# Earlier high parts and spread value products in the first group, and V's last half projected a step earlier

### What does this kernel compute?

```python
t = (x - mean) * jax.lax.rsqrt(var + EPS)
t = t * gamma[None, :, None, None] + beta[None, :, None, None]
t = t.reshape(B, C, H * W).transpose(0, 2, 1)
kqv = t @ W_kqv.T + b_kqv
q, k, v = jnp.split(kqv, 3, axis=-1)
s = jnp.einsum('bnc,bmc->bnm', q, k) / scale
attn = jax.nn.softmax(s, axis=-1)
o = jnp.einsum('bnm,bmc->bnc', attn, v)
o = o @ W_proj.T + b_proj
return o.transpose(0, 2, 1).reshape(B, C, H, W) + x
```

### What was edited?

For the first group alone the high and low parts come at a lag of six steps rather than seven (ScalarE's and GpSimd's steps 6 to 9), and the 24 value products are spread four a step over steps 10 to 15. Those of all other groups, and all the moves, keep their lags. In the last batch the second half of V is projected in step 5 rather than 6, and its high and low parts are made in step 6.

```diff
@@ -27,6 +27,8 @@
 PV_LAG = SLAB_LAG + GROUP + 1
 TURN_INVERSES_LAG, WRITE_INVERSES_LAG = 5, 6
 OUT_LAG = PV_LAG + GROUP
+FIRST_SLAB_LAG, FIRST_PV_LAG = SLAB_LAG - 1, PV_LAG - 2
+FIRST_STEPS = OUT_LAG - FIRST_PV_LAG
 BLOCK = 32
 BLOCKS = P // BLOCK
 HIGH_STEP, LOW_STEP = 3, 3
@@ -81,6 +83,18 @@
 
     event = lagged(pair, j, lag)
     return None if event and final(event) else event
+
+
+def first_group(event):
+
+    return isinstance(event[0], int) and event == (0, 0)
+
+
+def slab_event(pair, j, a):
+
+    if isinstance(pair, int) and pair == 0 and j < SLAB_LAG + GROUP:
+        return (0, 0) if j == FIRST_SLAB_LAG + a else None
+    return lagged_slab(pair, j, SLAB_LAG + a)
 
 
 def nth_chunk(batch, k):
@@ -401,9 +415,9 @@
             def step(pair, phase, j, first=False, last=False):
                 r = j % TILES
                 for a in range(BLOCKS):
-                    event = lagged_slab(pair, j, SLAB_LAG + a)
+                    event = slab_event(pair, j, a)
                     if event:
-                        slab_low_part(event[0] * PAIR_GROUPS + event[1], event[1] % 2, ring(phase, j, SLAB_LAG + a), a)
+                        slab_low_part(event[0] * PAIR_GROUPS + event[1], event[1] % 2, 0 if first_group(event) else ring(phase, j, SLAB_LAG + a), a)
                 if LOW_STEP <= r < LOW_STEP + BANKS and not (first and j < TILES) and not (last and j >= TILES):
                     parity = 1 - j // TILES
                     x_low_part(pair * 2 + (2 - parity), x_slot(phase + (1 - parity), parity), parity, r - LOW_STEP)
@@ -576,10 +590,10 @@
             def step(pair, phase, j, first=False, last=False):
                 batch, parity, r = pair * 2, j // TILES, j % TILES
                 for a in range(BLOCKS):
-                    event = lagged_slab(pair, j, SLAB_LAG + a)
+                    event = slab_event(pair, j, a)
                     if event:
                         slab_high_part(event[0] * PAIR_GROUPS + event[1], event[0] * 2 + event[1] // 2, event[1] % 2,
-                                       ring(phase, j, SLAB_LAG + a), a)
+                                       0 if first_group(event) else ring(phase, j, SLAB_LAG + a), a)
                 if last and j == PAIR - GROUP + WRITE_INVERSES_LAG:
                     write_last_inverses()
                 if j >= PAIR:
@@ -589,8 +603,10 @@
                     if j == LAST_READ:
                         read_last_inverses()
                     return
-                if r in OWN_HIGH:
+                if r in OWN_HIGH and not (last and parity and OWN_HIGH[r] == V1):
                     proj_high_part(batch + parity, OWN_HIGH[r], parity)
+                if last and parity and r == NEXT_HIGH:
+                    proj_high_part(BATCHES - 1, V1, 1)
                 if not (last and parity):
                     if r == HIGH_STEP and not (first and parity == 0):
                         x_high_part(*((pair, phase, 1) if parity == 0 else (pair + 1, phase + 1, 0)))
@@ -787,11 +803,13 @@
                     output(event[0] * PAIR_GROUPS + event[1], event[1], phase if j >= OUT_LAG - 1 else phase - 1)
                 if last and j in LAST_LOWS:
                     last_low_part(LAST_LOWS[j])
-                if r == PREVIOUS_LOW and j <= PAIR and not (first and j == 0):
+                if r == PREVIOUS_LOW and j < (PAIR if last else PAIR + 1) and not (first and j == 0):
                     proj_low_part(batch + (parity - 1), V1, 1 - parity % 2)
                 if j < PAIR:
                     if r in OWN_LOW:
                         proj_low_part(batch + parity, OWN_LOW[r], parity)
+                    if last and parity and r == NEXT_LOW:
+                        proj_low_part(BATCHES - 1, V1, 1)
                     if not (last and parity):
                         if r == NEXT_LOW:
                             proj_low_part(batch + (parity + 1), 0, 1 - parity)
@@ -896,12 +914,11 @@
             VALUE_PASSES = ((v_high, pt_high), (v_low, pt_high), (v_high, pt_low))
             VALUE_PRODUCTS = [(v, pt, t) for v, pt in VALUE_PASSES for t in range(TILES)]
             LOW_FROM = VALUE_PASSES.index((v_high, pt_low)) * TILES
-            QUARTER = len(VALUE_PRODUCTS) // GROUP
-
-            def value_quarter(group, batch, g, slot, q):
+            def value_part(group, batch, g, slot, q, parts=GROUP):
 
                 vbuf = g // GROUPS
-                for n in range(q * QUARTER, (q + 1) * QUARTER):
+                share = len(VALUE_PRODUCTS) // parts
+                for n in range(q * share, (q + 1) * share):
                     v, pt, t = VALUE_PRODUCTS[n]
                     if n == 0:
 
@@ -916,7 +933,7 @@
                                             start=(n == 0), stop=(n == len(VALUE_PRODUCTS) - 1))
                     if n == LOW_FROM - 1:
                         done.then_inc(highs_used, 1)
-                if q == GROUP - 1:
+                if q == parts - 1:
                     done.then_inc(value_sums_ready, 1)
 
             def last_turn(n):
@@ -924,6 +941,8 @@
                 pe.wait_ge(exp_ready, PAIRS * PAIR - GROUP + max(n, LAST_TILES[0]) + 1)
                 if n == 0:
                     pe.wait_ge(proj_low, nth_chunk(BATCHES - 1, V1) + 1)
+                if n == 1:
+                    pe.wait_ge(exp_ready, PAIRS * PAIR - 1)
                 if n == 2:
                     pe.wait_ge(last_low, 1)
                 for m in range(TILES):
@@ -949,14 +968,20 @@
                 parity, r = j // TILES, j % TILES
                 if j < PAIR:
                     score_tile(pair * PAIR + j, pair * 2 + parity, j)
+                if isinstance(pair, int) and pair == 0 and FIRST_PV_LAG <= j < OUT_LAG:
+                    value_part(0, 0, 0, 0, j - FIRST_PV_LAG, FIRST_STEPS)
                 for q in range(GROUP):
                     event = lagged_slab(pair, j, PV_LAG + q)
-                    if event:
+                    if event and not first_group(event):
                         group = event[0] * PAIR_GROUPS + event[1]
-                        value_quarter(group, event[0] * 2 + event[1] // GROUPS, event[1], ring(phase, j, PV_LAG + q), q)
+                        value_part(group, event[0] * 2 + event[1] // GROUPS, event[1], ring(phase, j, PV_LAG + q), q)
                 if j >= PAIR:
                     if j in LAST_TURNS:
                         last_turn(LAST_TURNS[j])
+                    return
+                if last and parity and r in (NEXT_PROJECT, NEXT_PROJECT + 1):
+                    if r == NEXT_PROJECT:
+                        project(BATCHES - 1, V1, 1, x_slot(phase, 1))
                     return
                 if r in OWN_PROJECT:
                     project(pair * 2 + parity, OWN_PROJECT[r], parity, x_slot(phase, parity))
```

### Where does the old version spend its time?

The page is one execution under the profiler, slowest core; times in us unless marked ns, Lnnn a source line. Parts: engine busy times, 40 slices in busy tenths (PEclk is TensorE's granted clock), DMA queues, the critical chain, the costliest instruction groups (busy, mean ns, idle before and its releaser), DMA issues.

```text
span 871.6 us, 14427 instructions
## 1 busy us (share of the span) xinstructions
PE 819.8 (94%) x3886; PEld 684.2 (79%) x3886; DVE 795.0 (91%) x964; ACT 681.0 (78%) x978; POOL 682.8 (78%) x326
## 2 busy tenths in 40 slices
PE   1087999999999999999999999999999999999998
PEld 1075888888888888888888888888888878888877
DVE  5779999999999999999999999999999999999974
ACT  4558878888887788888877888888788878888882
POOL 1106888898888888888888888888888978888882
PEclk9999999999999999999999999999999999999999
DMA  9918788988888889888888998898889988888791
GB/s 364 410 58 218 196 230 234 252 230 219 235 225 234 228 234 255 226 218 238 223 233 228 241 248 223 225 236 223 229 233 249 234 215 231 223 210 207 215 236 68
DMA packets 80044, 199.05 MB, mean 228 GB/s; under 512 B 27125, under 2 KB 27642, under 8 KB 79994
## 3 DMA queue, kind: packets, MB, share of 16 engines
q1 hardware_dynamic: 61020, 148.41, 58.5%
q10 hardware_dynamic: 18974, 50.11, 26.2%
HBM read 48.50 MB, written 17.83 MB: 76 GB/s over the span
## 4 chain that ended last, share of the span: by engine, by line
PE 89%; DMA 5%; DVE 2%; ACT 2%; issue 1%; ACTq 0%; SPq 0%; DVEq 0%
PE value_sums L915 38%; PE scores L891 13%; PE scores L892 13%; PE scores L893 13%; PE projected L871 6%; DMA turned<-in_x 4%; DMA pt_low<-turned 2%; PE projected L864 2%; PE projected L862 2%; PE projected L863 2%; DVE neg_max L696 1%; PE scores L850 1%; ACT probs L438 1%; DVE turned L708 1%; ACT probs L441 0%
## 5 line engine op out<-in xcount | busy, mean ns | idle before, releaser
L398 POOL TENSOR_TENSOR pt_low<-pt_low,pt_high 128x1024 fp32r<-128x1024 f32 x252 | 604.5, 2407 | 155.8 <-ACT pt_high L525 154.2
L696 DVE TENSOR_REDUCE neg_max<-scores 128x1 f32<-128x1024 f32 x256 | 309.5, 1209 | 40.3 <-PE scores L893 39.4
L573 ACT ACTIVATE probs<-scores,neg_max 128x1024 f32<-128x1024 f32 x254 | 283.5, 1116 | 78.7 <-DVE neg_max L696 74.7
L525 ACT CAST pt_high<-pt_low 128x1024 fp32r<-128x1024 f32 x252 | 264.4, 1049 | 73.9 <-DMA pt_low<-turned 46.2
L708 DVE STREAM_TRANSPOSE turned<-probs 128x1024 f32<-128x1024 f32 x252 | 308.0, 1222 | 0.0
L891 PE MATMUL scores<-x_high,y_high 128*128 128x512 f32 x512 | 206.3, 403 | 7.6 <-ACT probs L573 5.9
L892 PE MATMUL scores<-x_low,y_high 128*128 128x512 f32 x512 | 200.4, 391 | 0.0
L893 PE MATMUL scores<-x_high,y_low 128*128 128x512 f32 x512 | 199.5, 390 | 0.0
L915 PE MATMUL value_sums<-pt_high,v_high 128*128 128x512 f32 x504 | 134.9, 389 | 0.0
L915 PE MATMUL value_sums<-pt_low,v_high 128*128 128x512 f32 x504 | 134.7, 389 | 0.0
L915 PE MATMUL value_sums<-pt_high,v_low 128*128 128x512 f32 x504 | 134.6, 389 | 0.0
(11 more groups left out here) (134 smaller groups left out, 503.5 us busy)
## 6 DMA issues: line engine op xcount, KB each, us to landing
pt_low<-turned SPq DMA_DIRECT2D x630, 128.0 KB, 3.3
pt_low<-turned ACTq DMA_DIRECT2D x378, 128.0 KB, 3.4
x_in<-in_x SPq DMA_DIRECT2D x32, 512.0 KB, 5.2
inv_rows<-inverses SPq DMA_DIRECT2D x63, 256.0 KB, 4.1
out_dram<-x_in SPq DMA_DIRECT2D x31, 512.0 KB, 4.1
turned<-in_x SPq DMA_DIRECT2D x28, 512.0 KB, 7.6
inverses<-inv_blocks SPq DMA_DIRECT2D x63, 16.0 KB
out_dram<-x_in SPq DMA_DIRECT2D x2, 256.0 KB, 2.0
```

Source lines behind the costliest of these rows:

```text
L398: nc.gpsimd.tensor_tensor(slab(pt_low[:, slot, a]), raw_slab(slot, a), slab(pt_high[:, buf, a]).bitcast(F32), ALU.subtract).then_inc(pt_lo ...
L525: nc.scalar.copy(pt_high[:, buf, a].rearrange("p m i -> p (m i)"), raw_slab(slot, a)).then_inc(pt_high_ready, 1)
L573: nc.scalar.activation(prob, scores[j % 2][:, :], ACT.Exp, bias=neg_max[:, s:s + 1], scale=1.0, accum_out=row_sum[:, s:s + 1]).then_inc(ex ...
L696: nc.vector.tensor_reduce(neg_max[:, j % SMALL:j % SMALL + 1], scores[j % 2][:, :], axis=AX.X, op=ALU.max, negate=True).then_inc(max_ready, 1)
```

### How long did it take before?

| | |
|---|---|
| time, median of 3 | 873.42 us (872.25 to 873.78) |
| the profiled execution: time, span | 873.45 us, 871.6 us |
| PE busy | 819.8 us, 94% |
| DVE busy | 795.0 us, 91% |
| ACT busy | 681.0 us, 78% |
| POOL busy | 682.8 us, 78% |
| granted TensorE clock | 1.0 of full speed |
| PE busy in 60 to 65, 70 to 75, 80 to 85, 85 to 90 us | 3.51, 2.60, 4.36, 5.00 of 5 us |
| DVE busy in the same | 5.00, 5.00, 5.00, 4.24 of 5 us |
| PE busy in 840 to 850 us | 9.03 of 10 us |

### Faster or slower?

Change in run time: +0.41%.

The kernel became slower: 877.04 us in the median of 6 runs (875.68 to 877.46) against 872.94 us (872.25 to 873.78), a difference of the medians of 4.1 us. The ratio over the single runs is estimated at 1.0041 (3.6 us), with a 95% interval of 1.0031 to 1.0052. Timed again on another chip the ratio was 1.0029 (1.0017 to 1.0040).

What follows compares the result with a forecast made beforehand. TensorE was taken to bound the kernel from about step 12 of the first pair, VectorE setting the pace before. +8.0 - 1.8 - 0.9, less about 0.4, gave +4.9 us: 878.3 us, range 875.2 to 881.0.

Steps and rivals of the forecast that it cites:

- The main cause: Steps 6 to 8: ScalarE's slab copies wait ahead of the exponentials for moves just issued, TensorE idling along; +8.0 us.
- The first exponential: Step 6 on ScalarE: the exponential comes behind slab 0's copy and a short y_high part, near 73.0 us, +3.6 us.
- The chain of slabs 1 and 2: Steps 7 and 8: each slab's moves go out late, copy 1 near 77 us, exponential 8 some 8 us late.
- The early value products: Steps 10 and 11 on TensorE: eight of 24 products at 0.23 us each fill idle time, winning 1.8 us.
- VectorE's lighter queue: VectorE, which sets the pace at many early steps: its lighter queue gives back about 0.4 us.
- V's last half: At the end: ready earlier, so the first last turn need not wait 0.97 us for v_low; about 0.9 us won.
- The strongest way to the other side: Moves land sooner alone in the queues, slabs 1 and 2 cost nothing, both gains full: 872.5 us; faster overall had 0.04.

### Why was the prediction right?

It forecast 878.3 us from 873.4, 4.9 us slower; measured were 4.1 us on the first chip and 2.8 on the second. The main cause is the one it named, and its order of events holds. Two terms of the sum were sized too large, a cost (8.0 us, measured 4.6) and a gain (1.8 us, measured 1.3), and the half clock was not in it. That the total still came within 0.8 us on the first chip is in part luck: the delay that was counted too much stood in for the clock and for a wait far behind that were not counted.

**The main cause.** The change puts ScalarE's copy of each slab ahead of the exponential of its step, while ScalarE itself issues part of the moves of slabs 0 to 2 only one step earlier. ScalarE idled 3.14 us for slab 0, and 1.23 and 0.41 us for the next two; TensorE, which waits for the exponentials, idled 4.21 us in one piece, and its work of step 16 came 3.8 us late. With the four copies set behind the exponentials of the same steps, and all else of the change kept, the kernel took 872.6 us where the kernel before took 873.9: the loss was gone. With the earlier copies alone, without the spread and without V's move, it took 878.2 us against 873.9, and the loss was whole (4.3 us).

**The first exponential.** Forecast near 73.0 us for that of step 6, measured 72.99. This step was read off the rows alone: the landing of slab 0 depends on nothing that the change touches.

**The chain of slabs 1 and 2 was sized too long.** The exponential of step 8 was forecast 8 us late and was 4.6 us late. The prediction let each slab's moves go out with the exponential, after the copy and a short y_high or v_high part. In fact they were issued 0.12 us after the copy before had begun (71.58 after 71.46, 75.53 after 75.41), ahead of the work that stands before them in the program. So a link of the chain was 3.95 us and then 3.05 us from copy to copy. Before the change the same was to be seen in small: slab 2's first move had gone out ahead of the exponential of step 7 (ScalarE's timeline before):

```profile
72.31 0.51 ACTq L533 DMA_DIRECT2D pt_low<-turned  x1
72.78 1.11 ACT L573 ACTIVATE probs<-scores,neg_max 128x1024 f32<-128x1024 f32 x1
```

**A cost that was not in the sum: the clock.** Behind the idle of 4.21 us the granted clock was 0.50 for some 9 us (up to 83.0 us), and TensorE's products came at 0.43 us instead of 0.23. The scores of step 10 began 5.9 us late (82.11 against 76.23), though the exponential of step 8 was only 4.6 us late. With 16 products that nobody reads put into the stall, step 16 came 1.7 us earlier in one trace and 0.85 in another, where the clock fell for a shorter time. The times did not fall with it: on one chip the full change took 876.1 us and with these products 877.1. In the second of the two traces, waits of 1.4 us appeared after the loop; why is open. So of the 3.8 us by which step 16 was late, 1.7 are the half clock by the trace in which it did not fall, and 2.1 were left there (29.90 against 27.79 us from the exponential of step 5); what the clock costs at the end is not shown.

**The early value products.** Forecast 1.8 us for eight products in steps 10 and 11. From the traces with and without them, both with the early copies, it is 1.3 us up to step 16 (31.59 against 32.93 us from the exponential of step 5). The whole times do not show it: without these products and without V's move the kernel lost 4.3 us, where the full change lost 4.1 on one chip and 2.8 on another. Without the stall they won nothing, as TensorE then waits 2.02 us in step 10 for the last copy: steps 10 and 11 had idle time before the change, but the slabs were not there in time to fill it.

**VectorE's lighter queue.** The forecast took off 0.4 us for it, from no row. With the copies alone, without the spread, the delay shrank from 5.7 us at the scores of step 10 to 5.1 at step 16, so about 0.6 us was given back; no run shows that VectorE gave it.

**V's last half.** Forecast 0.9 us. With V's step changed alone, the kernel took 1.0 us less than before (872.86 against 873.87, interval of the ratio 0.9979 to 0.9997). Right in place and size: the wait of 0.97 us for v_low stood on the path that ends last.

**The strongest way to the other side,** that the later slabs would cost nothing and both gains come in full, at 872.5 us, did not come. The later slabs cost less than forecast, yet each still held ScalarE.

The sum as it came in the profiled executions: 3.80 us up to step 16, 0.26 in the loop, 0.58 more in a wait where ScalarE leaves its loop (1.42 against 0.84 us), 0.07 from the prologue, less 1.01 at the end, 3.7 in all. The forecast had 5.8 up to step 16 (8.0 - 1.8 - 0.4) and nothing in the loop. The wait where ScalarE leaves its loop was 1.42 and 1.37 us in the two traces of the full change and 0.49 to 1.12 us in the six others; whether the change makes it longer is open.

### What carries over to other kernels?

An engine that both issues a transfer and works on what it brings needs the whole landing time between the two in its own order of work. Before a consumer is moved earlier, look at who issues its input and when: if the producer's issue does not move with it, the engine waits in front of everything that stands behind, and here one step of lag turned three copies into 4.6 us of delay. And work may be moved earlier on the engine that idles only where its operands are already there; otherwise move the copy behind the urgent work of its step, which here cost nothing (and, but for V's step, won nothing that the runs can tell from noise: 872.6 us with both, 872.9 with V's step alone).

### What did the runs show of the hardware?

- One idle of 4.2 us of TensorE among the steps was enough for the granted clock to fall to 0.50 (in every trace that had it: two of the full change, one of the lag alone). Idles of up to 1.42 us left it at 1.00, and so did a single one of 2.02 us. With an idle of about 2.1 us, after one of 0.6 us, it stayed at 1.00 in one trace (2.08 us) and fell in another of the same kernel (2.15 us).
- ScalarE's DMA issues went out 0.12 us after a copy began, with an activation of 0.68 us and an exponential of 1.10 us standing between them in the program. From the issue of a slab's last two moves to its copy passed 3.83 us (71.58 to 75.41) and 2.93 us (75.53 to 78.46), with a DMA share of 0.89 in the window of the first and 0.39 in that of the second. Whether the share makes the difference, two values do not show.
- Where ScalarE leaves its loop it idles 1.24 to 1.79 us in the eight traces (1.48 before, 1.51 after the change), which no release explains; what of it reaches TensorE varied from 0.49 to 1.42 us.
